# Linear attention of a vision tower on Trainium2: scaling of one image's projections moved to ScalarE and GpSimd, value addition to GpSimd, input transposes placed before the outputs

## The edit

Four things change in stage b.

1. The projections of the second image of each pair are scaled by ScalarE (`scale_second`, a copy with a scale) and get their bias from GpSimd (`add_bias`, in place, two operations a group). VectorE keeps the first image, with both in one instruction, so it has four instead of eight of them a group.
2. The addition of the values that makes `h2` moves from VectorE to GpSimd (`add_values`), at the end of GpSimd's part of the step.
3. TensorE transposes the next group's input between `fold_output` and `outputs` of a step, instead of at the next step's start.
4. VectorE reduces the query norms before `finish` instead of after it.

```diff
@@ gpsimd
+        def add_bias(t):
+            for j in range(2):
+                pool.wait_ge(S["second_scaled"], 4 * t + (2 * j + 2))
+                second = QKV[t % 3][:, 2 * j:2 * j + 2, :, 64:128]
+                b = bias[:].rearrange("p (b c) -> p b c", b=4).unsqueeze(1).broadcast_to([128, 2, 4, 64])
+                nc.gpsimd.tensor_tensor(second, second, b, ALU.add).then_inc(S["second_ready"], 1)
+
+        def add_values(t, u):
+            pool.wait_ge(S["o1_ready"], t + 1)
+            pool.wait_ge(S["voh_ready"], t + 1)
+            nc.gpsimd.tensor_tensor(h2[t][:], O1[:], VOH[u % 2][:], ALU.add).then_inc(S["h2_ready"], 1)
+
         def step(t, u):
             if has(t - 1):
                 scale(t - 1, (u + 3) % 4)
             yield
+            if has(t):
+                add_bias(t)
             yield
+            if has(t - 2):
+                add_values(t - 2, u)
@@ scalar
         def squares(t, u):
-            act.wait_ge(S["qkv_ready"], 8 * t + 8)
+            act.wait_ge(S["qkv_ready"], 4 * t + 4)
+            act.wait_ge(S["second_ready"], 2 * t + 2)
...
+        def scale_second(t):
+            act.wait_ge(S["rstd_ready"], t + 1)
+            wait(act, "voh_ready", t - 2)
+            wait(act, "kv_mm", t - 2)
+            for j in range(2):
+                act.wait_ge(S["qkv_mm"], 2 * t + (j + 1))
+                for h in range(2):
+                    q = 2 * j + h
+                    nc.scalar.activation(QKV[t % 3][:, q, :, 64:128],
+                                         projected(t, j, 1)[:, 256 * h:256 * h + 256].rearrange("p (b c) -> p b c", b=4),
+                                         ACT.Copy, scale=RSTD[:, 2 * q + 1:2 * q + 2]).then_inc(S["second_scaled"], 1)
...
             roots(t, u)
+            if has(t):
+                scale_second(t)
@@ tensor
-            wait(pe, "qkv_ready", 4 * j if t == 0 else 8 * t if t == 1 else 8 * (t - 1) + 4 * j + 4)
+            for freed in ("qkv_ready", "second_scaled"):
+                wait(pe, freed, 2 * j if t == 0 else 4 * t if t == 1 else 4 * (t - 1) + 2 * j + 2)
...
         def step(t, u):
-            if has(t):
+            if t == 0:
                 transpose_in(t, u)
...
             if has(t - 2):
                 fold_output(t - 2)
+            if has(t + 1):
+                transpose_in(t + 1, u + 1)
+            if has(t - 2):
                 outputs(t - 2)
@@ vector
                 for h in range(2):
-                    for i in range(2):
-                        q = 2 * j + h
-                        nc.vector.scalar_tensor_tensor(
-                            QKV[t % 3][:, q, :, 64 * i:64 * i + 64],
...
+                    q = 2 * j + h
+                    nc.vector.scalar_tensor_tensor(
+                        QKV[t % 3][:, q, :, 0:64],
+                        projected(t, j, 0)[:, 256 * h:256 * h + 256].rearrange("p (b c) -> p b c", b=4),
+                        RSTD[:, 2 * q:2 * q + 1], bias[:].rearrange("p (b c) -> p b c", b=4),
+                        ALU.mult, ALU.add).then_inc(S["qkv_ready"], 1)
...
-        def finish(t, u):
+        def finish(t):
             dve.wait_ge(S["out_mm"], t + 1)
             dve.wait_ge(S["rq_ready"], t + 1)
             wait(dve, "h2_ready", t)
             nc.vector.tensor_tensor(tiles(O1[:]), tiles(pOUT[:]), each(RQ[:]), ALU.mult).then_inc(S["o1_ready"], 1)
-            dve.wait_ge(S["o1_ready"], t + 1)
-            dve.wait_ge(S["voh_ready"], t + 1)
-            nc.vector.tensor_tensor(h2[t][:], O1[:], VOH[u % 2][:], ALU.add).then_inc(S["h2_ready"], 1)
...
             if has(t - 2):
                 fold_norms(t - 2)
-                finish(t - 2, u)
             if has(t - 1):
                 query_norms(t - 1, (u + 1) % 2)
+            if has(t - 2):
+                finish(t - 2)
```

More of the change, by code:

```diff
@@ L841, in linear_attention_phase @@
     names = ("prep_pool ht_mm qkv_mm kv_mm qt_mm m_mm out_mm "
-             "ht_ready hsq_ready sums_ready m2_ready v0_ready v1_ready sd1_ready rstd_ready qkv_ready "
+             "ht_ready hsq_ready sums_ready m2_ready v0_ready v1_ready sd1_ready rstd_ready qkv_ready second_scaled second_ready "
              "sq_ready ss_ready se_ready f_ready scaled_ready voh_ready q2s_ready k2s_ready nq_ready nqm_ready "
@@ L965, in transpose_in @@
                 pe.wait_ge(tokens["logit_ready"], PAIRS)
-            if t < EARLY_GROUPS:
+            if t <= EARLY_GROUPS:
                 pe.wait_ge(tokens["h1_ready"], 2 * t + 2)
@@ L1088, in scale_projections @@
             dve.wait_ge(S["sd1_ready"], t + 1)
+            wait(dve, "second_scaled", 4 * t)
             nc.vector.reciprocal(RSTD[:], SD1[:]).then_inc(S["rstd_ready"], 1)
@@ L1095, in scale_projections @@
                 for h in range(2):
-                    for i in range(2):
-                        q = 2 * j + h
-                        nc.vector.scalar_tensor_tensor(
-                            QKV[t % 3][:, q, :, 64 * i:64 * i + 64],
-                            projected(t, j, i)[:, 256 * h:256 * h + 256].rearrange("p (b c) -> p b c", b=4),
-                            RSTD[:, 2 * q + i:2 * q + i + 1], bias[:].rearrange("p (b c) -> p b c", b=4),
-                            ALU.mult, ALU.add).then_inc(S["qkv_ready"], 1)
+                    q = 2 * j + h
[4 more added lines that the diff above has]
+                        ALU.mult, ALU.add).then_inc(S["qkv_ready"], 1)
         def fold_norms(t):
@@ L1417, in scores @@
                 pe.wait_ge(before["hsq_ready"], GROUPS)
-                pe.wait_ge(before["qkv_ready"], 8 * GROUPS)
+                pe.wait_ge(before["qkv_ready"], 4 * GROUPS)
+                pe.wait_ge(before["second_scaled"], 4 * GROUPS)
             if n == 0:
```

## The computation

```python
qkv = x @ W_qkv + b_qkv              # x = layernorm(h)
q, k, v = jnp.split(qkv, 3, axis=2)
q = q - mean(q); k = k - mean(k)     # over channels
q2, k2 = q * q, k * k
k2 = l2_normalize(k2 / (sum(k2) + 1e-7), over tokens)
q2 = l2_normalize(q2 / (sum(q2) + 1e-7), over channels)
kv = einsum('bnc,bnd->bcd', k2, v)
t2 = einsum('bnc,bcd->bnd', q2, kv) / sqrt(N)
h = h + (v + t2) @ W_out + b_out
```

## Where the time went without the edit

| | before |
|---|---|
| time, median of 3 runs | 594.39 us (593.57 to 596.93) |
| profiled execution's own time | 593.79 us |
| span of its slowest core (core 6) | 592.0 us; the other cores 583.6 to 590.4 us |
| PE, PEld, DVE busy | 494.9, 284.6, 389.7 us (84%, 48%, 66%) |
| ACT, POOL busy | 310.6, 245.8 us (52%, 42%) |
| mean granted TensorE clock, all cores | 0.913 to 0.932 |

### One profiled run, no edit

The page is one execution under the profiler, slowest core; times in us unless marked ns, Lnnn a source line. Parts: engine busy times, 40 slices in busy tenths (PEclk is TensorE's granted clock), DMA queues, the critical chain, the costliest instruction groups (busy, mean ns, idle before and its releaser), DMA issues. The chain is left out here.

```text
span 592.0 us, 11219 instructions; the slowest of 8 cores (583.6 to 592.0 us)
## 1 busy us (share of the span) xinstructions
PE 494.9 (84%) x4064; PEld 284.6 (48%) x4076; DVE 389.7 (66%) x763; ACT 310.6 (52%) x688; POOL 245.8 (42%) x230
## 2 busy tenths in 40 slices
PE   1797988988889765657899999999296989999997
PEld 0343554455444334553665767667163434444443
DVE  2654888988999786766438486598256775454543
ACT  3676777867754323421436657566357354343442
POOL 0046667567222022241124546443245355655551
PEclk9999999999999797757559999999758999999999
DMA  8960033120000002000200001000930237675510
GB/s 239 343 213 2 1 144 143 21 125 1 3 1 3 0 2 87 1 1 0 75 0 2 2 1 37 2 2 3 198 73 3 45 74 157 135 157 114 120 40 19
DMA packets 17175, 38.29 MB, mean 65 GB/s; under 512 B 6624, under 2 KB 6880, under 8 KB 16096
## 3 DMA queue, kind: packets, MB, share of 16 engines
q1 hardware_dynamic: 17120, 37.57, 23.9%
HBM read 34.29 MB, written 1.18 MB: 60 GB/s over the span
## 5 line engine op out<-in xcount | busy, mean ns | idle before, releaser
L2040 PE MATMUL bank<-h,d_wsb 64*128 64x512 f32 x176 | 88.6, 629 | 8.8 <-DVE d_hidden L2097 6.6
L1998 ACT ACTIVATE d_silu<-bank 128x512 f32<-128x512 f32 x88 | 52.5, 597 | 74.6 <-PE bank L2041 71.6
L1253 POOL TENSOR_TENSOR c_pr<-c_pr,c_rsum 128x512 f32<-128x512 f32 x48 | 50.5, 1055 | 77.4 <-DVE c_rsum L1636 77.4
L1338 ACT ACTIVATE c_pr<-bank,c_mx 128x128 f32<-128x128 f32 (+1 forms) x128 | 52.5, 421 | 53.5 <-DVE c_mx L1629 53.5
L2041 PE MATMUL bank<-d_gate_slots,d_wsb 64*128 64x512 f32 x128 | 66.3, 638 | 0.0
L1629 DVE TENSOR_REDUCE c_mx<-bank 128x2 f32<-128x512 f32 (+1 forms) x48 | 32.8, 685 | 48.4 <-PE bank L1434 36.7
L2097 DVE TENSOR_TENSOR d_more_hidden<-d_silu,bank 128x512 f32<-128x512 f32 x56 | 38.3, 684 | 31.9 <-ACT d_silu L1998 31.6
L630 DVE TENSOR_TENSOR a_prod<-bank,a_q 128x512 f32<-128x512 f32 x64 | 43.7, 684 | 15.5 <-PE bank L534 15.0
L388 ACT ACTIVATE a_wbc<-bank 128x512 f32<-128x512 f32 x64 | 34.6, 593 | 35.6 <-PE bank L556 35.6
L1978 POOL TENSOR_TENSOR d_gate_slots<-h,d_gate_slots 128x512 f32<-128x512 f32 x32 | 41.6, 1313 | 22.9 <-DMA d_gate_slots<-gate_lines 22.9
L2040 PEld LDWEIGHTS bank<-h,d_wsb 64*128 64x128 f32 x176 | 29.8, 190 | 41.7 <-DVE d_hidden L2097 16.5
(11 more groups left out here) (245 smaller groups left out, 1154.2 us busy)
## 6 DMA issues: line engine op xcount, KB each, us to landing
a_x<-in_x SPq DMA_DIRECT2D x4, 2048.0 KB, 12.1
d_gate_slots<-gate_lines SPq DMA_DIRECT2D x16, 512.0 KB, 8.5
a_early<-in_x SPq DMA_DIRECT2D x3, 2048.0 KB, 28.4
d_gate_slots<-gate_lines SPq DMA_DIRECT2D x16, 252.0 KB
a_early<-in_x SPq DMA_DIRECT2D x4, 512.0 KB, 9.9
h<-c_ft SPq DMA_DIRECT2D x16, 128.0 KB, 2.4
d_gate_slots<-gate_lines SPq DMA_DIRECT2D x8, 168.0 KB
d_wsb<-in_wd SPq DMA_DIRECT2D x1, 1056.0 KB, 4.7
```

The lines of the kernel that those rows point to most:

```text
L1253: nc.gpsimd.tensor_tensor(p, p, each(RSUM[n % 4][:, 0:segments], 512 // segments), ALU.mult).then_inc(S["probs_ready"], 1)
L1338: last = nc.scalar.activation(PR[n % 4][:, o], pS[n % 3][:, o], ACT.Exp, bias=MX[n % 3][:, b:b + 1], accum_out=SUM[n % 4][:, b:b + 1])
L1998: nc.scalar.activation(SG[k][:], pH1[own(t, n)][:], ACT.Silu).then_inc(S["silu_ready"], 1)
L2040: nc.tensor.matmul(pH1[own(t, n)][:], wsb[gate_rows, cols], F2[u][gate_rows, :], start=True, stop=True)
```

## On the chip

Faster: a run takes 0.75% less time than it did.

| | before | changed |
|---|---|---|
| time, median of 9 runs each | 594.10 us (592.94 to 596.93) | 590.31 us (588.54 to 592.60) |
| ratio | | 0.9925, 95% interval 0.9903 to 0.9948 |
| span of the profiled execution, slowest core | 592.0 us (core 6) | 590.3 us (core 0) |
| spans of all its cores | 583.6 to 592.0 us, median 589.6 | 579.7 to 590.3 us, median 581.9 |
| DVE, ACT, POOL busy | 389.7, 310.6, 245.8 us | 384.9, 316.7, 260.8 us |

The kernel is 3.8 us faster by the medians, 4.5 us by the ratio. In the two profiled executions the median core's span fell by 7.7 us and the slowest one's by 1.7 us; the changed kernel's was one of its longer executions (592.07 us).

The account below looks back on a forecast made before the run. No engine was taken as saturated in the linear attention; VectorE's queue sets each step's length. 1.2 + 0.8 + 0.2 + 2.0 + 2.6 - 1.8 = 5.0 us off 594.39 us, predicted 589.5 us, range 585.8 to 593.3.

Parts of the forecast that it names:

- a danger: Before the causal attention's projections: TensorE, left idle longer, keeps its low clock (0.51 at 246 to 264 us) longer, eating the gain.
- The loop takes 9.9 us in place of 11.9.: Linear attention, step 2 to step 3: halved scaling, with query norms filling VectorE's wait for outputs, saves 2.0 us.
- Stage c starts 2.6 us sooner after step 3's scaling.: End of step 3: less scaling, norms and addition on VectorE let the causal attention start about 2.6 us sooner.
- 0.8 us in step 0: Linear attention's step 0: the second projection waits for the first one's scaling, which halves, saving about 0.8 us.
- 1.4 us across the barrier: Around the barrier: ScalarE no longer waits for transposes, about 1.2 us saved, plus 0.2 us at the block's end.
- Step 4 gives 1.8 us back: Stage c's start: `c_ur` waits for output and value addition on GpSimd, so VectorE's copy comes 1.8 us later.
- The sum: All savings less step 4's give-back, from the linear attention into the causal attention: 5.0 us off 594.39 us.
- The strongest counter-case: GpSimd additions far dearer or delaying the barrier, TensorE's low clock longer before stage c: 598 us; slower by over 0.5%: 0.07.

## Review

### Why the prediction came out as it did

The prediction was 5.0 us off 594.39 us, which makes 589.4 and was put as 589.5 us; the kernel took 590.31 us, 3.8 us less by the medians and 4.5 us by the ratio of 0.9925. The direction and size held. Two of its steps were mis-sized, by 1.4 and 2.7 us; two others came out better, by 0.7 and 0.6 us, and what TensorE's clock does behind the changed code, which it had named only as a danger and at another place, goes with the rest of the gain. That the total came so near is in part luck.

**Main cause.** VectorE has four scalings instead of eight a step, does the query norms while it waits for the outputs, and no longer adds the values. From the first scaling of the linear attention to VectorE's first instruction of the causal attention (`c_w_in`, which scales its weights) that took 7.2 us off (57.5 to 50.3 us, medians of eight cores). 4.5 us of it were given back before the first `c_urt` copy, with which VectorE feeds the causal attention's projections (15.2 to 19.7 us), so that the schedule gained 2.6 us (72.6 to 70.0 us). The rest of the gain lies behind that point, in code that didn't change. There a core's time goes with how long TensorE's granted clock was at 0.50. On the 64 cores of eight profiled executions (both kernels and six variants of them) that clock was at half for 6 to 30 us in the 45 us behind the first `c_urt` copy. From that copy to its end a core took 313 to 315 us where it was 6 to 7 us, 316 to 319 us where it was 12 to 13, 318 to 320 us where it was 18 to 19, and 321 to 327 us where it was 20 or more, whatever the kernel. The median core had 24.7 us of it before and 12.5 us after.

- *"The loop takes 9.9 us in place of 11.9."* Right: 9.3 us in place of 12.0, medians of eight cores. Without the transposes moved it was 9.0 us, with only them moved 12.1 us, so it is the relief of VectorE. With the value addition back on VectorE it was 9.9 us; how the rest divides between the halved scaling and the query norms' new place no run shows.
- *"Stage c starts 2.6 us sooner after step 3's scaling."* Right, a little more: 8.5 us became 5.3 us.
- *"0.8 us in step 0, 1.4 us across the barrier."* This step was mis-sized: 0.2 us and 0.6 us by the medians (25.3 to 25.0 and 11.8 to 11.2 us). I priced the transposes ahead as free. In step 0 they run while TensorE is at half clock and the tokenizer waits for it (1.11 us for the four in front of its matmuls, where they had taken 0.66 us behind them); moving only them made that step 0.85 us longer. With them put back in the changed kernel, step 0 to 1 took 24.2 us, so the halved scaling alone was worth 1.1 us there, and the total stayed the same (0.9933 against 0.9925). Behind the barrier ScalarE did find the transposes done, but at the end of the step VectorE waited for `b_kvd`, ScalarE's copy of products that TensorE computed at half clock: 0.7 us on four cores and 0.3 us on two, where in the kernel before five of eight cores had not waited and three 0.5 us.
- *"Step 4 gives 1.8 us back, since `c_ur` queues behind the value addition on GpSimd."* The mechanism was right: `c_ur` (GpSimd's operation that the `c_urt` copy needs) ran 2.0 us after the output instead of 0.7 us before it, for a loss of 2.1 us; the addition takes 1.26 us on GpSimd and not 1.05. But as the whole give-back 1.8 us was far too small: it was 4.5 us. With the value addition alone back on VectorE the stretch was 14.95 us instead of 19.7.
- *What was missed.* VectorE's scalings from SBUF to SBUF stand still while GpSimd works. The four `c_w_in` took 3.07 us in place of 0.83 on every core, 2.2 us on the path; GpSimd's two memsets, which the additions pushed behind them, are in that stretch too. Just before it `b_nqm`, a scaling of the query norms, stood still for 0.9 us in the same way and held the outputs' scaling back by an estimated 0.7 us. Two useless GpSimd additions put beside the four `c_w_in` in the kernel before stretched those to 2.17 us and made that kernel slower, 1.0033 (1.0005 to 1.0060). The Trainium skill, "SBUF — State Buffer", section "Who interferes with whom", states that VectorE and GpSimd share a pair of ports as an exclusive lock, that a `tensor_scalar` in a two-port mode needs it, and that the later one "fully blocks". The trace agrees: an instruction over 8 elements a partition (`b_nqm`) took 1.09 us in place of 0.17, until GpSimd's addition beside it ended, while a reduction over 512 elements beside GpSimd took 0.69 us as ever. The diff put 2.5 us of bias additions and 1.3 us of value addition into the very stretch where VectorE prepares weights with such instructions, so this could have been read ahead.
- *The sum.* Up to `c_urt` it should have been 5.0 us and was 2.6 us. What filled part of the gap goes with TensorE's clock. In step 5 TensorE waits 0.94 and 0.70 us; on some cores its granted clock then falls to 0.50 (1.2 GHz) and stays there for 16 us or more with the engine busy all the time, on others it stays at 1.00 (2.4 GHz) or falls later, for 6 to 7 us. Eight score matmuls take 2.07 us on the former, 1.15 us on the latter. A core of the first kind needs about 21 to 23 us from the first `c_urt` copy to the first maxima, one of the second 17 to 20 us, and in the profiled executions seven of eight cores were of the first kind before, three of eight after. So the median core's span fell by 7.7 us (589.6 to 581.9 us), three times what the schedule won. (Over all comparable executions it was alike: the median core took 581.8 us in eight of the changed kernel, and 590.0 and 589.5 us in 21 and 12 of the kernel before that ran beside the experiments.) The slowest core sets the time, and it was of the first kind in both executions: from its first scaling on it took 397.2 us before and 393.8 us after, of which 2.2 us lie ahead of `c_urt`, none in the stretch to the maxima and 1.2 us behind it.
- *That the total can move without a gain of the steps* was measured twice, and both times the cores' clock had moved with it. With only the transposes moved the steps were 1.0 us longer, and the kernel was faster, 0.9968 (0.9946 to 0.9989). With eighteen useless matmuls in TensorE's waits the kernel before gained 4 us, 0.9937 (0.9905 to 0.9969), and in its profiled execution the clock behind them fell at 288 us or later on five cores and not at all on three.
- *The strongest counter-case*, dearer GpSimd additions and a longer low clock before stage c, happened in its first half (1.26 us each) and not in its second: on most cores the clock was at 0.50 from 260 to 270 us in both kernels and back at 1.00 by 275 to 280 us.

The Trainium skill, "TensorE: Matmul & The Clock Gate", section "What's actually happening", says that the clock's level depends on how busy the engine has been of late and that the moment of a change is not tied to the kernel's start. That the same program had the clock at 0.50 from 284 to 300 us on core 0 and at 1.00 on core 6 of the same execution agrees with it.

**What stays open.** Why more cores kept the clock after the change than before, and how much of the last 1 to 2 us on the slowest core is due to it, wasn't separated: with eighteen matmuls added in TensorE's waits to keep it busy, the clock still fell on five of eight cores of both kernels. The two then lay 3.5 us apart (591.13 and 587.62 us), and so did their medians from the first scaling to `c_urt` (73.1 and 69.6 us): this fits 2.6 us of schedule plus 1 us, but also a schedule worth all of it.

### What to carry to other kernels

- When work moves to GpSimd, look at what VectorE does at that moment, not only at GpSimd's own idle time: scalings from SBUF to SBUF waited for it, those over 8 elements a partition as well as those over 128. And look at what stands behind the moved work in GpSimd's queue, across the border to the next stage.
- With eight cores the slowest one is the metric. Take a change apart core by core between fixed landmarks: the steps' own gain here (2.6 us) was smaller than the scatter between cores on later, unchanged code (8 to 10 us), which goes with TensorE's clock, and a total within 0.5% can't be put down to a change without that.
- A move of "free" instructions forward is free only if the engine isn't what its neighbours wait for at the new place.

### What the runs showed of the hardware that I had not expected

- A VectorE scaling of 128x8 took 1.09 us beside a GpSimd addition, 0.17 us alone; four of 128x128 took 3.07 us, 0.83 us alone. The price of a 128x512 operation on GpSimd depends on its operands: 1.04 us where the second one is a broadcast factor (`c_ur`, `b_q2n`), about 1.25 to 1.30 us for two whole tiles or for the bias in place on blocks of 64 columns. The forecast had taken 1.05 us from the wrong one.
- TensorE stayed at half clock for 16 us while its busy share was full (284 to 300 us, core 0 of the changed kernel), and the same program ended 10.6 us later there than on another core of the same execution, where the clock held (590.3 and 579.7 us); 9.3 us of it lie behind the first `c_urt` copy.
- Eighteen matmuls that compute nothing, in waits of under 2 us, made a kernel of 595 us 4 us faster.
